# Three of four layer norms applied by ScalarE (scale and shift per token) instead of VectorE

## The diff under test

The x_hat tiles of norms 1, 2 and 3 are written by ScalarE as Identity(rstd * x + shift), with shift = -mean * rstd per token. GpSimd makes -mean (`below`) ahead of the power that gives rstd, and the product (`shift`) behind it. ScalarE waits for the shift in the slots in which VectorE waited for rstd. Norm 0 stays on VectorE.

```diff
--- before.py
+++ after.py
@@ -172,6 +172,8 @@
         mean_var = [sb(f"mean_var{n}", [P, NT, 2]) for n in range(4)]
         var_eps = [sb(f"var_eps{n}", [P, NT]) for n in range(4)]
         rstd = [sb(f"rstd{n}", [P, NT]) for n in range(4)]
+        below = [sb(f"below{n}", [P, NT]) for n in range(4)]
+        shift = [sb(f"shift{n}", [P, NT]) for n in range(4)]
         x_hat = [sb(f"x_hat{n}", [P, NT, D]) for n in range(4)]
         h_tok = sb("h_tok", [P, NT, D])
         h_sq = sb("h_sq", [P, NT, D])
@@ -237,7 +239,7 @@
         modrow_ps modcol_ps mod_ready gate_step modrow_done mod_stored w_scaled bias_exp
         w_turn_ps w_turn_done w_fold_ps neg_filled ones_loaded
         mod_loaded gb1_loaded x_loaded
-        ln0_stat ln0_mv ln0_rs ln0_hat ln1_stat ln1_mv ln1_rs ln1_hat
+        ln1_below ln2_below ln3_below ln1_shift ln2_shift ln3_shift ln0_stat ln0_mv ln0_rs ln0_hat ln1_stat ln1_mv ln1_rs ln1_hat
         ln2_stat ln2_mv ln2_rs ln2_hat ln3_stat ln3_mv ln3_rs ln3_hat
         h_scaled h_done h_sq_done h_sum_done rms_done hn_done gh_done xh_done wog_done wg0_done
         hn_ps hn_copied uzg_ps g_done ut_done dt_done
@@ -469,8 +471,18 @@
                                             ALU.add).then_inc(s[f"ln{n}_rs"], 1)
                 pool.wait_ge(s[f"ln{n}_rs"], 2 * b + 1)
                 stand_alone(pool, b)
+                if n > 0:
+                    nc.gpsimd.tensor_scalar(below[n][:, :], mean_var[n][:, :, 0], -1.0, None,
+                                            ALU.mult).then_inc(s[f"ln{n}_below"], 1)
                 nc.gpsimd.tensor_tensor(rstd[n][:, :], var_eps[n][:, :], neg_half[:, :],
                                         ALU.pow).then_inc(s[f"ln{n}_rs"], 1)
+                if n > 0:
+                    pool.wait_ge(s[f"ln{n}_rs"], 2 * b + 2)
+                    stand_alone(pool, b)
+                    pool.wait_ge(s[f"ln{n}_below"], b + 1)
+                    stand_alone(pool, b)
+                    nc.gpsimd.tensor_tensor(shift[n][:, :], below[n][:, :], rstd[n][:, :],
+                                            ALU.mult).then_inc(s[f"ln{n}_shift"], 1)
 
             def diff(n, b):
 
@@ -641,6 +653,13 @@
             nc.scalar.activation(exp_bias[:, :], exp_bias[:, :], ACT.Exp).then_inc(s["bias_exp"], 1)
             act.wait_ge(s["mod_ready"], 1)
 
+            def normalize(n, b, src, half):
+
+                act.wait_ge(s[f"ln{n}_shift"], b + 1)
+                for t in range(2 * half, 2 * half + 2):
+                    nc.scalar.activation(x_hat[n][:, t], src[:, t], ACT.Identity, scale=rstd[n][:, t:t + 1],
+                                         bias=shift[n][:, t:t + 1]).then_inc(s[f"ln{n}_hat"], 1)
+
             def to_channels(n, b, src):
 
                 act.wait_ge(s[f"hc{n}_ps"], b + 1)
@@ -677,6 +696,9 @@
                     act.wait_ge(s["col_ready"], NU * G + k + 1)
                     nc.scalar.activation(probs[:, g % 2, k], col_bank[(g + k) % 2][:, :], ACT.Exp)\
                         .then_inc(s["exp_done"], 1)
+                for n, (src, start) in enumerate(((x1, T_HAT1), (x2, T_HAT2), (x3, T_HAT3))):
+                    if T in (start, start + 1):
+                        normalize(n + 1, b, src, T - start)
                 if T == T_SQ:
                     act.wait_ge(s["h_done"], b + 1)
                     nc.scalar.activation(h_sq[:, :, :], h_tok[:, :, :], ACT.Square).then_inc(s["h_sq_done"], 1)
@@ -1171,7 +1193,7 @@
                             dve.wait_ge(s[ready], (16 if n == 0 else 1) * (b + 1))
                         ln_stats(n, b, src, T - start)
                     start = (T_HAT0, T_HAT1, T_HAT2, T_HAT3)[n]
-                    if T in (start, start + 1):
+                    if n == 0 and T in (start, start + 1):
                         normalize(n, b, src, T - start)
                 if T == T_SUM and not first:
                     rms_sum(b)
```

## The computation

```python
def _layernorm(x, axis=-1, eps=1e-05):
    m = jnp.mean(x, axis=axis, keepdims=True)
    v = jnp.var(x, axis=axis, keepdims=True)
    return (x - m) / jnp.sqrt(v + eps)
...
    h = _layernorm(x, axis=-1) * (1 + ca) + sa          # norm 0
    x = x + ga * _L0_attn_ref(h, ...)                   # rmsnorm, gates, scan over 512 tokens
    h = _layernorm(x, axis=-1) * (1 + cb) + sb          # norm 1
    x = x + gb * _L0_ffn_ref(h, ...)                    # r * (relu(k)^2 @ W_v)
...
    h = _layernorm(x, axis=-1) * (1 + ca) + sa          # norm 2
    x = x + ga * _L1_attn_ref(h, ...)                   # causal softmax attention, 16 heads of 8
    h = _layernorm(x, axis=-1) * (1 + cb) + sb          # norm 3
    x = x + gb * _L1_ffn_ref(h, ...)
    return x
```

## The kernel as it stood

| | |
|---|---|
| time, median of 3 runs (lowest to highest) | 551.44 us (547.82 to 558.68) |
| profiled execution: time, span | 553.03 us, 551.2 us |
| busy: PE, DVE, ACT, POOL | 457.8, 385.4, 286.5, 233.0 us |
| share of the span | 83%, 70%, 52%, 42% |
| granted TensorE clock, mean | 0.876 of full speed |

### Its profile

How to read it: one execution, slowest core, us unless ns; L and a number is a source line. 1 busy time by engine, 2 the same in 40 slices (tenths; PEclk the granted TensorE clock), 3 DMA queues, 4 the chain that set the end, 5 groups by cost and what they waited for, 6 DMA issues and landing times.

```text
span 551.2 us, 15181 instructions
## 1 busy us (share of the span) xinstructions
PE 457.8 (83%) x6070; PEld 265.2 (48%) x6070; DVE 385.4 (70%) x1061; ACT 286.5 (52%) x523; POOL 233.0 (42%) x366
## 2 busy tenths in 40 slices
PE   7677566878889888898989897989897986889886
PEld 3465343345345544454445544544554553444464
DVE  5664448697788987889687759995888675764222
ACT  1022501756573658456844666567647763564521
POOL 3314635635551666166715573567245403211110
PEclk9799877879886989599968797989689998978799
DMA  5200470271128004700471025401540171000000
GB/s 135 76 20 1 112 113 2 93 115 43 27 89 116 27 2 132 114 29 4 130 108 36 3 74 118 82 4 56 115 62 3 56 146 32 22 9 2 2 25 20
DMA packets 40772, 32.45 MB, mean 59 GB/s; under 512 B 7157, under 2 KB 39414, under 8 KB 40702
## 3 DMA queue, kind: packets, MB, share of 16 engines
q1 hardware_dynamic: 36782, 29.18, 24.8%
q10 hardware_dynamic: 3920, 2.31, 2.1%
HBM read 19.43 MB, written 11.56 MB: 56 GB/s over the span
## 4 chain that ended last, share of the span: by engine, by line
PE 43%; DVE 23%; issue 12%; POOL 11%; ACT 4%; DMA 3%; SPq 3%; POOLq 0%; DVEq 0%; ACTq 0%
PE pv_bank L864 9%; DVE row_max L1139 8%; PE col_bank L840 5%; PE row_bank L822 5%; PE end L767 4%; PE front L767 4%; POOL rstd L472 3%; SPq L339 2%; PE end L876 2%; DMA q_stack<-max_rows 2%; PE front L948 2%; PE front L761 2%; DVE stats L991 2%; DVE x_hat L1006 2%; PE row_bank L805 2%
## 5 line engine op out<-in xcount | busy, mean ns | idle before, releaser
L1139 DVE TENSOR_REDUCE row_max<-row_bank 128x1 f32<-128x384 f32 (+3 forms) x448 | 183.7, 452 | 81.5 <-PE row_bank L805 80.5
L678 ACT ACTIVATE probs<-col_bank 128x512 f32<-128x512 f32 x288 | 167.0, 593 | 114.5 <-PE col_bank L805 113.2
L822 PE MATMUL row_bank<-k_stack,q_stack 48*64 48x512 bf16 (+7 forms) x1024 | 125.3, 325 | 26.6 <-DVE row_max L1139 24.4
L840 PE MATMUL col_bank<-q_stack,k_stack 51*64 51x512 bf16 (+7 forms) x1024 | 125.6, 325 | 14.4 <-DMA q_stack<-max_rows 7.2
L864 PE MATMUL pv_bank<-probs,v_aug 128*32 128x256 f32 (+3 forms) x1536 | 99.1, 357 | 0.0
L822 PEld LDWEIGHTS row_bank<-k_stack,q_stack 48*64 48x64 bf16 x1024 | 41.0, 111 | 110.9 <-DVE row_max L1139 68.5
L805 PE MATMUL row_bank<-mask_row,identb 64*64 64x128 bf16 (+1 forms) x576 | 67.5, 231 | 0.0
L805 PE MATMUL col_bank<-mask_col,identb 64*64 64x128 bf16 (+1 forms) x576 | 67.2, 230 | 0.0
L840 PEld LDWEIGHTS col_bank<-q_stack,k_stack 51*64 51x64 bf16 x1024 | 41.1, 112 | 35.0 <-ACT probs L678 14.4
L864 PEld LDWEIGHTS pv_bank<-probs,v_aug 128*32 128x32 f32 x1536 | 33.4, 112 | 25.8 <-issue 8.5
L472 POOL TENSOR_TENSOR rstd<-var_eps,neg_half 128x4 f32<-128x4 f32 x32 | 35.9, 1122 | 17.4 <-DVE var_eps L1000 15.1
(11 more groups left out here) (161 smaller groups left out, 762.3 us busy)
## 6 DMA issues: line engine op xcount, KB each, us to landing
k_stack<-k_parts SPq DMA_DIRECT2D x14, 384.0 KB, 8.2
q_parts<-qk_part SPq DMA_DIRECT2D x8, 384.0 KB, 2.9
q_stack<-q_parts SPq DMA_DIRECT2D x16, 192.0 KB
k_parts<-qk_part SPq DMA_DIRECT2D x7, 384.0 KB, 2.6
mod<-mod_rows SPq DMA_DIRECT2D x8, 320.0 KB, 3.3
x_in<-in_L_attn_x SPq DMA_DIRECT2D x8, 256.0 KB, 2.8
q_stack<-q_parts SPq DMA_DIRECT2D x16, 128.0 KB
q_stack<-max_rows SPq DMA_DIRECT2D x128, 3.0 KB
```

The lines of the kernel that those rows point to most:

```text
L678: nc.scalar.activation(probs[:, g % 2, k], col_bank[(g + k) % 2][:, :], ACT.Exp)\
L822: pe.matmul(dst[row:row + HP, c0:c0 + size], q_stack[row:row + HALF, q, t, HP * i:HP * (i + 1)], k_stack[row:row + HALF, q, t, 0:size], st ...
L840: pe.matmul(dst[HP - row:2 * HP - row, c0:c0 + size], k_stack[row:row + KB, q, t, HP * i:HP * (i + 1)], q_stack[row:row + KB, q, t, HP * i:L],
L1139: op = nc.vector.tensor_reduce(dst[:, pair, i:i + 1], src[:, c0:c0 + HP * (i + 1)], AX_X, ALU.max)
```

## A guess before measuring

No one engine was taken to bound the kernel; what counts is which wait ends last around each norm. 551.4 - 6 (DVE relief) + 5 (full batches) + 5 (filling, draining) = 555.4 us; predicted 555, range 545 to 565.

## On the chip

Change in run time: +2.2%.

The kernel after takes 564.00 us (median of 6 runs, 556.66 to 568.96) against 548.00 us for the kernel before in the same comparison (median of 6, 545.81 to 558.68). The ratio is 1.0223, with a 95% interval of 1.017 to 1.0275: about 12 us slower, and the interval leaves open whether by more than 2%. Executions of one kernel spread by up to 4%, so a ratio compares only those within 1.5% of the fastest of their kernel; the medians are of all of them.

A forecast was written before the change was run, and what follows sets the result against it.

The forecast's parts named there:

- within 2%: Whole kernel: time changes by under 2% either way, chance 0.77; faster by more had 0.07, slower by more 0.16.
- VectorE's relief wins about 6 us: DVE beside row_max: time saved is partly won, as PE waits there; 0.7 us per batch, about 6 us in all.
- a tile costs ScalarE 0.35 us: ACT's 96 added instructions: estimated at 0.35 us each, 34 us in all, from rows of 262 and 779 ns.
- norm 3 in the full batches costs 5 us: Fourth norm: split wait grows 0.55 us, r_tanh ends near 302.4, product starts 0.4 to 1 us later; six batches, 5 us.
- The reason given for it: Every norm: latency, as two more POOL steps come before the first x_hat, about 0.55 us, worst at the fourth norm.
- filling and draining lose 5 us: Filling and draining batches, where little covers a norm: about seven norms lose 0.8 us each, 5 us.
- The other side named: Whole kernel: ACT's stalls stay in its idle time, DVE relief counts 1.5 us per batch; ends at about 541 us.

## Review

### Why the prediction was right in direction and too small

The main cause of the 2.2% is that ScalarE, and no longer VectorE, waits for the shift and writes the x_hat tiles. With the two GpSimd steps and the waits for the shift kept, but both on VectorE, the kernel took 552.17 us, ratio 0.9974 (0.9913 to 1.0034); on ScalarE 1.0223 (1.017 to 1.0275). ScalarE's stream is in order, each batch puts 12 tiles of 0.48 us into it, and what PE needs next is either these tiles themselves (norms 1 and 2) or stands behind them (max_rows at norm 3). A second, smaller cause is the GpSimd steps: executions of the kernel before lie on a line of 3.3 us per 0.01 of TensorE's granted clock, and against that line (an estimate) the kernel with the steps alone is 4.5 ± 2.2 us slower, and the kernel after 12.3 ± 1.5 us.

- **Direction and range.** Predicted were 555 us, 0.7% over the 551.44 us then known, with 545 to 565 as the range and "within 2%" as the likeliest case. Measured were 564.00 us and +2.2%: slower, as forecast, but three times as much, and at the edge of the range. That the number lies in the range is in part luck, since the range was wide and the steps below had errors.
- **Step: VectorE's relief wins about 6 us.** PE's wait for row_max fell from 24.4 to 20.4 us only, against the kernel before. VectorE's idle time ahead of row_max rose from 81.5 to 117.0 us, 35.5 us, while its busy time fell by 27.4 us: what it was freed of became waiting. With the GpSimd steps but the tiles on VectorE, PE waited 26.7 us for row_max, so against that kernel the relief is 6.3 us. These traces ran at clocks of 0.858 to 0.893, and the relief's own size in time was not separated.
- **Step: a tile costs ScalarE 0.35 us.** This term was mis-sized. It took 0.48 us, and a pair 0.87 to 0.88 us where VectorE's pair took 0.60. The estimate lay nearer to the row of 0.26 us, a copy with immediate operands, though the row of 0.78 us for 512 columns with scale and bias per partition stood beside it, 0.18 us more than the 0.60 us of r_tanh with the same columns and no such operands. The Trainium skill, "ScalarE: Activation LUTs", in the section "What ACT_TABLE_LOAD costs", gives 186 ns and 0.833 ns per element, 93 ns for each [128,1] operand, and about 93 ns of overlap between two. An estimate from that page's figures is 479 ns for one tile of 128 columns with both operands and 865 ns for two in a row, and the trace agrees (482 ns, 0.87 us).
- **Step: norm 3 in the full batches costs 5 us, by the stand at the shift and the later split.** The local events came as forecast: r_tanh ended at 307.57, which is 302.5 on the clock of the kernel before (302.4 forecast), PE's wait for the split grew from 0.93 to 1.37 us, and the next product came 0.54 us late (0.4 to 1 forecast). But the chain was followed one step too short. The second pair of x_hat pushed max_rows back as well, and the transposes of o_heads, which wait for max_rows, came 1.48 us late in that period. PE's wait for max_rows rose from 4.9 to 10.7 us over the kernel.
- **The reason given for it was half of it.** The prediction put the loss down to latency. The later split is real: the GpSimd steps alone put the transposes of o_heads 0.4 to 0.5 us later in a period. The stand alone adds nothing: with ScalarE standing the full 1.97 us at the shift of norm 3 but VectorE applying the norm, they came 7.00 us behind the norm's statistics, and 6.98 us with the GpSimd steps alone. The tiles with next to no stand would not have made PE wait for max_rows either, by the timeline: with GpSimd's gate work moved so that the stand shrank to 0.39 us, ScalarE reached max_rows at 6.33 us, against 6.23 us with the stand alone. With the stand and the tiles it came at 7.76 us and the transposes at 8.08 us. So ScalarE has slack there for either, and not for both. The whole kernel with the stand alone took 550.37 us, ratio 0.9914 (0.9856 to 0.9972), at equal clock 4.5 ± 1.5 us over the kernel before. With all of the change but these tiles two slots later, where ScalarE no longer stands at norm 3's shift, it took 567.76 us, and PE waited 11.2 us for the tiles themselves (1.1 us in the kernel before).
- **Step: filling and draining lose 5 us.** About right in place, and in part for another reason. PE's wait for x_hat at front rose from 10.0 to 12.5 us, and to 11.9 us with the GpSimd steps alone. Where nothing covers a norm, four tiles took 1.66 us on ScalarE against 1.12 us on VectorE. With only norms 1 and 2 on ScalarE this wait was 15.2 us and the kernel at 1.0139 (1.0098 to 1.0179), so these norms cost time; how much of it in filling and draining was not separated.
- **The other side named** (541 us, if ScalarE's stalls stay in its idle time and the relief counts for 1.5 us per batch). The stall alone does stay in idle time, the stall with the tiles does not, and the relief was not that large: PE's wait for row_max fell by 4.0 us in all.

Norm 3 alone on ScalarE had the ratio 1.0105 (1.0011 to 1.02), norms 1 and 2 alone 1.0139; the sum agrees with the whole, so both parts are real, and neither is nearly all of it.

What stays open: the one kernel that removed the stand and kept the tiles in place also delayed the maximum split (PE's wait for it went from 6.4 to 10.4 us), so what the stand costs in time, with the tiles there, was not measured; that both together make the loss at max_rows is read from the timelines, and a kernel with the tiles, without the stand and with the split in its place was not run. It took 571.46 us, ratio 1.0361, at clocks of 0.853 to 0.865; at equal clock it is 12.9 us over the kernel before, like the kernel after. By the ratio the kernels with the GpSimd steps alone and with the stand alone are as fast as the kernel before or slightly faster, at equal clock each is 4.5 us slower, and whether their higher clock came by chance was not separated. Where the tiles' time turns into waiting of PE is shown; a full balance is not, since the profiled executions ran at different clocks (0.858 to 0.895).

### What to carry to other kernels

Before work moves to an engine that the page shows as half idle, list what that engine has to deliver in the very slots the work goes to, and follow each of those deliveries to the next wait of the bottleneck; an idle share of 48% says nothing about slack there. Count the freed engine's time as a gain only up to the bottleneck's own waits for it (here 24.4 us, which fell by 4.0). Price an instruction from a row with the same kind of operands, not only the same size, and hold a new wait and new busy time together against the slack of the stream behind them: here a stand of 1.97 us alone moved nothing at PE, two pairs of tiles of 0.87 us with hardly a stand did not make max_rows late, and both together cost PE 1.1 us in a period. Before a small difference is read from a ratio, look whether the executions on its two sides ran at the same granted clock.

### What the runs showed of the hardware

- A ScalarE Identity on 128x128 float32 with scale and bias per partition takes 482 ns in the median; VectorE's tensor_scalar with two operands per partition takes 340 ns on the same tile. The Trainium skill, "Trainium Architecture — The Big Picture", in "The five engines, in one table", lists simple arithmetic as what ScalarE is not for, with VectorE up to about 3 times faster per element; the trace agrees in direction, with a factor of 1.4 at 128 columns.
- Time follows TensorE's granted clock between executions of one program: the kernel before took 544.37 us at 0.901 and 559.23 us at 0.859, about 3.3 us per 0.01 over 32 executions, and the distance is more than the change itself. Spans of two single profiles can't be compared to better than that without looking at the clock first.
- A GpSimd operation on 4 columns took 0.20 to 0.24 us as a rule, but 0.62 to 0.66 us for the `below` of norm 3 in the full batches; in the one shown above (304.27 us) VectorE was running a tensor operation with two inputs. The power took 1.03 to 1.04 us as a rule, and 1.56 us at 299.08 us of the kernel before, again beside such an operation. That this is the cause was not tested.
